# Activation transposes as DMAs in three of five passes, inverse roots on GpSimd, and one wait per down-weight piece

**Profiler page.** How to read it: one execution, slowest core, us unless ns; L and a number is a source line. 1 busy time by engine, 2 the same in 40 slices (tenths; PEclk the granted TensorE clock), 3 DMA queues, 4 the chain that set the end, 5 groups by cost and what they waited for, 6 DMA issues and landing times.

```text
span 2037.4 us, 28926 instructions; the slowest of 8 cores (2024.0 to 2037.4 us)
## 1 busy us (share of the span) xinstructions
PE 1945.6 (95%) x11072; PEld 1054.9 (52%) x11072; DVE 700.1 (34%) x1098; ACT 524.2 (26%) x575; POOL 368.0 (18%) x593
## 2 busy tenths in 40 slices
PE   3599999999999999999999999999999999999996
PEld 2488854455444444455444444445444444488852
DVE  5557233443431132353441222252421222131134
ACT  3676300553431000274342000053230000031101
POOL 5134310121312100121221200012111100032200
PEclk9799999999999999999999999999999999999998
DMA  7978986744466533674546643283466544299854
GB/s 203 303 235 299 366 314 218 275 166 148 164 225 221 184 143 112 217 262 173 172 159 234 221 166 147 94 306 131 160 206 212 191 155 149 79 350 393 290 218 164
DMA packets 87252, 429.22 MB, mean 211 GB/s; under 512 B 10192, under 2 KB 10192, under 8 KB 67024
## 3 DMA queue, kind: packets, MB, share of 16 engines
q0 software_dynamic: 74880, 342.39, 48.3%
q1 hardware_dynamic: 12240, 84.99, 12.2%
HBM read 225.76 MB, written 33.55 MB: 127 GB/s over the span
## 4 chain that ended last, share of the span: by engine, by line
PE 87%; DMA 5%; DVE 3%; ACT 2%; issue 2%; DVEq 0%; ACTq 0%; SPq 0%; POOLq 0%
PE ps L959 30%; PE ps L918 27%; PE ps L930 26%; DMA arena<-wg 4%; PE ps L788 2%; PE ps L805 2%; DVE arena L1053 1%; DMA arena<-wu 1%; PE ps L835 1%; PE ps L837 1%; ACT arena L687 0%; DMA arena<-uprev 0%; ACT L758 0%; ACT arena L649 0%; DVE arena L1177 0%
## 5 line engine op out<-in xcount | busy, mean ns | idle before, releaser
L918 PE MATMUL ps<-arena 128*128 128x512 bf16 (+1 forms) x3520 | 648.4, 338 | 10.8 <-DMA arena<-wg 7.8
L930 PE MATMUL ps<-arena 128*128 128x512 bf16 (+1 forms) x3520 | 646.5, 337 | 4.8 <-DMA arena<-wu 3.8
L959 PE MATMUL ps<-arena 128*128 128x512 bf16 x2816 | 608.6, 379 | 0.0
L918 PEld LDWEIGHTS ps<-arena 128*128 128x128 bf16 x3520 | 345.2, 98 | 280.6 <-issue 15.0
L930 PEld LDWEIGHTS ps<-arena 128*128 128x128 bf16 x3520 | 343.0, 98 | 265.9 <-issue 7.4
L959 PEld LDWEIGHTS ps<-arena 128*128 128x128 bf16 x2816 | 275.5, 98 | 331.9
L758 ACT ACTIVATE arena<-ps,arena 128x512 bf16<-128x512 f32 (+1 forms) x220 | 132.1, 601 | 1220.1 <-PE ps L918 1219.3
L1228 DVE SCALAR_TENSOR_TENSOR arena<-ps,arena 128x512 bf16<-128x512 f32 (+1 forms) x220 | 141.5, 643 | 769.1 <-PE ps L930 736.4
L513 POOL DMA_DIRECT2D arena<-wg x220 | 118.2, 537 | 677.6 <-PE ps L918 583.2
L1237 DVE TENSOR_SCALAR arena<-arena 128x5632 bf16<-128x5632 bf16 x76 | 123.8, 1629 | 317.9 <-DMA arena<-wd 317.9
L518 POOL DMA_DIRECT2D arena<-wu x220 | 121.1, 550 | 521.5 <-PE ps L930 516.6
(11 more groups left out here) (114 smaller groups left out, 613.1 us busy)
## 6 DMA issues: line engine op xcount, KB each, us to landing
arena<-wg POOLq DMA_DIRECT2D x220, 512.0 KB, 4.5
arena<-wu POOLq DMA_DIRECT2D x220, 512.0 KB, 4.0
arena<-wd POOLq DMA_DIRECT2D x76, 1408.0 KB, 6.0
arena<-uprev SPq DMA_DIRECT2D x16, 1024.0 KB, 9.0
arena<-u SPq DMA_DIRECT2D x16, 1024.0 KB, 13.3
x1sp<-arena SPq DMA_DIRECT2D x16, 1024.0 KB, 4.9
arena<-x1sp SPq DMA_DIRECT2D x16, 1024.0 KB, 10.7
out<-arena SPq DMA_DIRECT2D x16, 1024.0 KB, 8.0
```

Of the source, the lines that this page charges most:

```text
L918: mm = t.matmul(ffn_bank(p, 2 * hb)[:, 0:n_tok], wgb[b][:, kt * 128:(kt + 1) * 128], xnt[p % 2][:, kt * n_tok:(kt + 1) * n_tok], start=(kt ...
L930: mm = t.matmul(ffn_bank(p, 2 * hb + 1)[:, 0:n_tok], wub[b][:, kt * 128:(kt + 1) * 128], xnt[p % 2][:, kt * n_tok:(kt + 1) * n_tok], start ...
L959: mm = t.matmul(s2_bank_ap(p, dg, ti), Hbuf[:, hb * n_tok + ti * 128: hb * n_tok + (ti + 1) * 128], wdp[r][:, o * 512:(o + 1) * 512], star ...
```

**Old kernel.**

| | before |
|---|---|
| time, median of 3 (lowest to highest) | 2042.53 us (2040.91 to 2044.07) |
| profiled execution | 2039.08 us |
| its span on the slowest core | 2037.4 us |
| cores, shortest to longest span | 2024.0 to 2037.4 us |
| mean granted TensorE clock, all cores | 0.988 to 0.990 |
| busy TensorE / VectorE / ScalarE / GpSimd | 1945.6 / 700.1 / 524.2 / 368.0 us |
| chain that ended last: TensorE / DMA / VectorE / ScalarE | 87% / 5% / 3% / 2% |

**Reference program.**

```python
# x: (4, 4096, 2048) float32
y = ssm(layernorm(x))                       # scan over time, 32 complex states, plus D * input
x = x + layernorm(y)
g = silu(((wq_gate - 128) * s_gate) @ layernorm(x))
h = g * (((wq_up - 128) * s_up) @ layernorm(x))
x = x + layernorm(((wq_down - 128) * s_down) @ h)
def layernorm(x): return (x - mean(x)) / sqrt(var(x) + 1e-5)
```

**Modification.** In passes 2, 3 and 4 (counted from 0) the transposes on TensorE and the ScalarE copies after them are replaced by `dma_start_transpose` from SBUF to SBUF, one for each tile of 128 x 2,048 bf16, issued by SyncE among its other transfers. Passes 0 and 1 keep TensorE's. The slots of passes 2 to 4 are spaced differently. From pass 1 on the square root and the reciprocal become an addition and a power of -0.5 on GpSimd, which also issues the weights; pass 0 and the last normalization of the last pass keep the old form. Each of the four first down-weight pieces waits for the buffers in its own place only, and most of them are issued at other steps. In the diff, `QD` is the first pass that uses DMA transposes.

```diff
-FRONT = {4: (0, 1, 2, 3, 5, 6, 9, 10), 2: (0, 1, 2, 3)}
-BUS = {4: (5, 7, 10, 14), 2: (5, 7)}
-BACK = {4: (11, 15, 19, 23), 2: (11, 15)}
-LASTSLOT = {4: 32, 2: 24}
-OFF = (0, 4, 4, 4)
-WD0_ISSUE = ((33, 35, 37, 40), (36, 38, 40, 42), (36, 38, 40, 42),
-             (29, 32, 35, 38), ())
-WD0_CONV = ((38, 40, 42, 44), (39, 41, 43, 44), (39, 41, 43, 44),
-            (33, 36, 39, 42), ())
+FRONT = ((0, 1, 2, 3), (0, 1, 2, 3, 5, 6, 9, 10),
+         (0, 1, 3, 4, 6, 7, 10, 11), (0, 1, 3, 4, 6, 7, 10, 11),
+         (0, 1, 3, 4))
+BUS = ((5, 7), (5, 7, 10, 14), (6, 9, 12, 16), (6, 9, 12, 16), (6, 9))
+BACK = ((11, 15), (11, 15, 19, 23), (12, 16, 20, 24), (12, 16, 20, 24),
+        (12, 16))
+LASTSLOT = (24, 32, 34, 34, 26)
+QD = 2
+OFF = (0, 5, 5, 6)
+WD0_ISSUE = ((25, 29, 33, 37), (30, 33, 37, 40), (30, 33, 37, 40),
+             (31, 34, 37, 40), ())
+WD0_CONV = ((30, 34, 38, 42), (34, 37, 41, 44), (34, 37, 41, 44),
+            (35, 38, 41, 44), ())
...
-L4_APPLY = ((2, 3, 4, 5),) * 4 + ((2, 4, 11, 13),)
+L4_APPLY = ((2, 3, 5, 6),) * 4 + ((2, 4, 11, 13),)
...
+        def transpose_a(q, j):
+            fi = fi0(q) + j
+            blk = fi // 2
+            q_.wait_ge(a_app, fi + 1)
+            if blk >= 2:
+                q_.wait_ge(bu_mm, blk - 1)
+            if q >= 2 and j < 4:
+                q_.wait_ge(res_ok, OT[q - 2] + NO[q - 2])
+            q_.dma_start_transpose(
+                t1T[blk % 2].rearrange("p (k t) -> p k t", k=16)[
+                    :, :, (fi % 2) * 128:(fi % 2) * 128 + 128],
+                t1buf[fi % 2][:, :]).then_inc(t1t_in[fi % 4], 16)
+        def transpose_x(q, k):
+            q_.wait_ge(xn_ok, OT[q] + k + 1)
+            if k == 0 and q >= 2:
+                q_.wait_ge(res_ok, OT[q - 2] + NO[q - 2])
+            q_.dma_start_transpose(
+                xnt[q % 2][:, 0:16 * PASS[q]].rearrange(
+                    "p (k t) -> p k t", k=16)[
+                    :, :, k * 128:k * 128 + 128],
+                xnbuf[:, :]).then_inc(xnt_in, 16)
...
-            if p + 1 < NP:
+            if p + 1 < QD:
                 for j in range(4, 2 * NO[p + 1]):
                     u_tile(p + 1, j)
                 for k in range(NO[p + 1]):
                     x1_store(p + 1, k)
+            elif p + 1 < NP:
+                for j in range(2 * NO[p + 1]):
+                    if NO[p + 1] == 4 and j in (4, 5):
+                        u_tile(p + 1, j + 2)
+                    transpose_a(p + 1, j)
+                    if NO[p + 1] == 4 and j in (0, 1):
+                        u_tile(p + 1, j + 4)
+                for k in range(NO[p + 1]):
+                    x1_store(p + 1, k)
+                    transpose_x(p + 1, k)
             if p + 1 < NP:
...
+        def rsqrt(out, mid, var, n, done):
+            g.tensor_scalar(mid, var, EPS_LN, None, ALU.add).then_inc(p_ve,
+                                                                      1)
+            pve[0] += 1
+            g.wait_ge(p_ve, pve[0])
+            g.wait_ge(konst, 10)
+            g.tensor_tensor(out, mid, c_mh[:, 0:n], ALU.pow).then_inc(done,
+                                                                      1)
+        pve = [0]
+        def rsqrt_a(fi):
+            g.wait_ge(a_mv, fi + 1)
+            g.wait_ge(a_app, fi - 1)
+            rsqrt(rs_a[fi % 2], sd_a[fi % 2], mv_a[fi % 2][:, 1:2], 1, a_rs)
+        def rsqrt_y(go):
+            g.wait_ge(y_mv, go + 1)
+            g.wait_ge(x1_ok, go - 1)
+            rsqrt(rs_y[go % 2], sd_y[go % 2], mv_y[go % 2][:, 1:2], 1, y_rs)
+        def rsqrt_x(go):
+            g.wait_ge(x_mv, go + 1)
+            g.wait_ge(xn_ok, go - 1)
+            rsqrt(rs_x[go % 2], sd_x[go % 2], mv_x[go % 2][:, 1:2], 1, x_rs)
+        def rsqrt_4(p):
+            n = NO[p]
+            g.wait_ge(l4_mv, OT[p] + n)
+            if p >= 1:
+                g.wait_ge(l4_app, OT[p])
+            rsqrt(rs4[:, 0:n], sd4[:, 0:n],
+                  mv4.rearrange("p (t c) -> p t c", c=2)[:, 0:n, 1], n,
+                  l4_rs)
+        def roots(q, s):
+            for k in range(NO[q]):
+                if s == BACK[q][k] + 2:
+                    rsqrt_y(OT[q] + k)
+                if s == BACK[q][k] + 5:
+                    rsqrt_x(OT[q] + k)
+            for j in range(2 * NO[q]):
+                if s == FRONT[q][j]:
+                    rsqrt_a(fi0(q) + j)
...
+        def t1_free(q, j):
+            fi = fi0(q) + j
+            if q < QD:
+                g.wait_ge(tp_mm, 2 * tj["a", fi] + 2)
+            else:
+                g.wait_ge(t1t_in[fi % 4], t1t_count(fi))
+        def piece_free(q, r):
+            last = NO[q] - 1
+            k = min(r + 1, last)
+            g.wait_ge(xn_ok, OT[q] + k + 1)
+            for b in range(k + 1):
+                g.wait_ge(x1_out[b], 16 * scnt_at(q, b))
+            if r >= 1:
+                g.wait_ge(a_app, fi0(q) + 2 * NO[q])
+            if r >= 2:
+                t1_free(q, 2 * NO[q] - 2)
+                t1_free(q, 2 * NO[q] - 1)
+                g.wait_ge(skip_ok, OT[q] + NO[q] - NO[0])
+            if r == 3:
+                if q < QD:
+                    g.wait_ge(tp_mm, 2 * tj["x", OT[q] + last] + 2)
+                else:
+                    g.wait_ge(xnt_in, xnt_count(OT[q] + last))
...
+                if p >= 1 and hb == L4_ROOT:
+                    rsqrt_4(p - 1)
                 if p + 1 < NP:
                     s = hb - OFF[p]
+                    roots(p + 1, s)
                     for k in range(NO[p + 1]):
-                        at = (FRONT[NO[p + 1]][front_of(k)] + 3 if k < 2
-                              else BACK[NO[p + 1]][k - 2] + 5)
+                        at = (FRONT[p + 1][front_of(k)] + 3 if k < 2
+                              else BACK[p + 1][k - 2] + 5)
                         if s == at:
                             skip_term(OT[p + 1] + k)
                 for r in range(len(WD0_ISSUE[p])):
                     if hb != WD0_ISSUE[p][r]:
                         continue
-                    if r == 0:
-                        g.wait_ge(tp_mm, 2 * jobs_through(p + 1))
-                        g.wait_ge(xn_ok, OT[p + 1] + NO[p + 1])
-                        g.wait_ge(skip_ok, OT[p + 1] + NO[p + 1] - NO[0])
-                        for b in range(4):
-                            if scnt_at(p + 1, b):
-                                g.wait_ge(x1_out[b], 16 * scnt_at(p + 1, b))
+                    piece_free(p + 1, r)
                     down_piece(p, 0, r)
...
-                s_.wait_ge(tp_mm, 2 * tj["a", fi - 2] + 2)
+                if fi - 2 < fi0(QD):
+                    s_.wait_ge(tp_mm, 2 * tj["a", fi - 2] + 2)
+                else:
+                    s_.wait_ge(t1t_in[(fi - 2) % 4], t1t_count(fi - 2))
...
-            if go >= 1:
+            if 1 <= go <= OT[QD]:
                 s_.wait_ge(tp_mm, 2 * tj["x", go - 1] + 2)
+            elif go > OT[QD]:
+                s_.wait_ge(xnt_in, xnt_count(go - 1))
...
-            no, fr, bk = NO[q], FRONT[NO[q]], BACK[NO[q]]
+            no, fr, bk = NO[q], FRONT[q], BACK[q]
             if not late:
-                for j in range(2 * no):
-                    if s == fr[j] + 1:
-                        sqrt_a(fi0(q) + j)
-                for k in range(no):
-                    if s == bk[k] + 3:
-                        root_y(OT[q] + k)
-                    if s == bk[k] + 6:
-                        root_x(OT[q] + k)
                 for j in range(2 * no):
                     if s == fr[j] + 2:
                         apply_a(q, j)
                 for k in range(no):
                     if s == bk[k] + 7:
                         apply_x(OT[q] + k)
-            else:
+            elif q < QD:
                 for j in range(2 * no):
...
-                    if hb == L4_ROOT:
-                        l4_root(p - 1)
...
-            wait_evac(t, tj["a", 2 * blk + 1], 0)
-            wait_evac(t, tj["a", 2 * blk + 1], 1)
+            if q < QD:
+                wait_evac(t, tj["a", 2 * blk + 1], 0)
+                wait_evac(t, tj["a", 2 * blk + 1], 1)
+            else:
+                for fi in (2 * blk, 2 * blk + 1):
+                    t.wait_ge(t1t_in[fi % 4], t1t_count(fi))
...
-                for j in range(2 * no):
+                for j in range(2 * no if q < QD else 0):
                     if s == fr[j] + 3:
                         transposes(q, tj["a", fi0(q) + j],
...
-                    if s == bk[k] + 8:
+                    if s == bk[k] + 8 and q < QD:
...
-            wait_evac(t, jobs_through(p) - 1, 0)
-            wait_evac(t, jobs_through(p) - 1, 1)
+            if p < QD:
+                wait_evac(t, jobs_through(p) - 1, 0)
+                wait_evac(t, jobs_through(p) - 1, 1)
+            else:
+                t.wait_ge(xnt_in, xnt_count(OT[p] + NO[p] - 1))
...
-            v.wait_ge(a_sd, fi + 1)
-            if fi >= 2:
-                v.wait_ge(a_app, fi - 1)
```

(48 more changed lines are left out.)

**Forecast.** TensorE was taken to bound the three stretches where the change acts. Taking 30 x 0.89 = 26.7 us off it gave 2042.5 - 27 = 2016 us; with a little given back to late weights, 2018 us, range 2007 to 2050 us.

**Outcome.** Run time went down by 1.5%.

| | before | after |
|---|---|---|
| time, median | 2042.4 us | 2009.6 us |
| ratio, 95% interval | | 0.9846 (0.9832 to 0.9861) |
| profiled execution, its span | 2039.1, 2037.4 us | 2008.7, 2006.9 us |
| busy TensorE / VectorE / ScalarE / GpSimd | 1945.6 / 700.1 / 524.2 / 368.0 us | 1918.8 / 699.8 / 299.9 / 428.2 us |

The account below looks back on a forecast made before the run.

Parts of the forecast that it names:

- its largest term: Passes 2, 3 and 4: 30 tiles of sixteen transposes, 0.89 us each, leave TensorE's path, 26.7 us.
- The inverse roots and the ScalarE copies are off [the path]: Inserted-layer stretches: ScalarE busy 118.87 of 315 us; work taken off it gains only leftover waits, 0.9 to 4 us a stretch.
- three stretches with an inserted layer: Where the change acts: TensorE busy 314.07 of 315, 313.55 of 315 and 325.98 of 330 us, at granted clock 1.00.
- a little given back to late weights: Most of the gain arrives, a little lost to late weights: 2018 us expected, against the sum of 2016.
- The slack of 10.4 us: Gate weights, two buffers: may take three product blocks of 3.45 us; landing after 4.5 us leaves about 6 us spare.
- the way named as the strongest to the other side: Short-run transposes hold DMA engines, delaying weights or the apply: 2 to 3 us TensorE wait for each of 30, about 2090 us.
- The piece waits: Down-weight pieces' new waits and earlier loads: a few microseconds at most, since TensorE hardly waits at the stretches' ends.

**Why the prediction held, and which steps of it failed.**

The prediction was 2018 us with a range of 2007 to 2050, faster with a chance of 0.76; 2009.6 us were measured. The direction and the range held. The sum behind it was right in its largest term and wrong in two others, which partly cancelled: the inverse roots, put at nothing, gave 10.6 us, and the late weights, put at 2 us, took about 7. That the range held is in part luck: without what the late weights took back, the time would have lain below its lower end.

Where the time went shows in the lengths of four stretches, in each of which TensorE makes a pass's gate and up products while the layer of the next pass is inserted (from the first product, or the end of the down product before, to the first down product; us, mean of the cores in one profiled execution):

| stretch | before | inverse roots on GpSimd alone | all of the change but the DMA transposes | after |
|---|---|---|---|---|
| pass 0, none moved | 196.3 | 186.9 | 188.9 | 189.7 |
| pass 1, 12 tiles moved | 329.9 | 331.7 | 331.1 | 321.3 |
| pass 2, 12 tiles moved | 332.7 | 332.1 | 330.8 | 326.5 |
| pass 3, 6 tiles moved | 320.1 | 319.8 | 316.7 | 311.3 |

**The main cause.** Transposes in passes 2 to 4 were work on an engine that had hardly any idle time in their stretches (1.2 to 3.4 us each, mean of the cores). The prediction said: 30 tiles of 0.89 us, 26.7 us off TensorE, and a step that TensorE bounds gets shorter by what is taken off it. TensorE's busy time fell from 1945.6 to 1918.8 us, 26.8 us, and a kernel that made these transposes twice, all of them on TensorE, took 26.8 us longer than the one that made them once. With all transposes put back on TensorE and the rest of the change kept, the kernel took 2030.3 us (ratio 0.9944), so the DMA transposes bring 20.0 of the 31.5 us (with an uncertainty of about 5 us).

**The step that failed: "The inverse roots and the ScalarE copies are off [the path]".** For the copies of passes 2 to 4 nothing speaks against it: without them no stretch got shorter by more than its transposes had taken on TensorE, within 0.1 us. For the roots it is wrong. Moved alone to GpSimd, with nothing else of the change, they took the kernel to 2030.8 us (ratio 0.9948), 10.6 us, a third of the gain. The prediction spoke of three stretches with an inserted layer; there is a fourth, in the first pass. It read ScalarE's share where passes of 512 tokens run (118.87 busy of 315 us) and took it for all. The first pass has 256 tokens, so a step there is half as long, but a tile needs as much of ScalarE: 7.1 us, of which 2.6 us are two table loads, against 4.4 us of TensorE. There ScalarE sets the pace for some steps. With the roots moved for the layer in this pass only, the kernel took 2032.5 us (ratio 0.9942): the whole gain of the roots. With the roots on GpSimd but idle Sqrt activations back on ScalarE it took 2041.9 us (ratio 0.9986): ScalarE's own time was the cause, for most of the gain (three quarters of it by the ratio, all of it by pass 0's stretch, 196.9 us), and not the chain of engines through which the root went. In the passes of 512 tokens a step with its transposes lasts 2 x 3.45 + 0.89 = 7.8 us, longer than ScalarE's tile (7.1 us, and 0.2 more for the wider Silu), and the roots give nothing there.

The traces place this gain: the stretch of pass 0 is 9.4 us shorter with the roots moved, and the other three do not differ by 2 us. TensorE's idle time in it fell from 11.4 to 4.6 us. Most of the rest is its granted clock, 0.976 in the mean of this stretch before and 0.987 with the roots moved, which is worth 2.3 us: before, it fell 12 times on the eight cores to the lower of its two levels (1.2 and 2.4 GHz), for 3.4 us each time, during or shortly after a wait of TensorE of 2.2 to 2.7 us; with the roots moved it did not fall there.

The Trainium skill, in "ScalarE: Activation LUTs", section "What ACT_TABLE_LOAD costs", gives 1283 ns for a table load and about 1380 ns more for a drain at each switch. For the load this case's traces agree: 1283 ns is the mean of all loads, 61 of them in front of the Silu before, and one there after. The drain does not show: a load of 1.28 us at 96.24 us starts 0.02 us after the normalization before it ends, and the Silu behind it starts at 97.54 us.

**The term that was mis-sized: "a little given back to late weights".** The prediction put it at about 2 us (2016 to 2018). It is 26.8 - 20.0 = 6.8 us, with the uncertainty of the 20.0. Between the kernel with all transposes on TensorE and the kernel after, TensorE's idle time rose by 6.0 us (gaps over 0.25 us, mean of the cores, 59.4 to 65.4), and 4.5 us of it are waits for gate and up weights from 675 to 1180 us. While pass 3's input tiles are turned, weights land after 9.3 us and not 4. The slack of 10.4 us, worked out from three product blocks, was the right one to look at, and the way named as the strongest to the other side (transposes that hold the DMA engines until weights come late) is thus real. But it does not act on each tile: nearly all of it falls into the stretch of pass 2, which is 4.3 us shorter than without DMA transposes, for 10.7 us taken off TensorE. That of pass 1 gave 9.8 of 10.7 us, and that of pass 3 all of its 5.3.

What was missed is how heavy a transpose gets where the queues are full. SyncE's queue used 12.2% of 2037.4 us for 85.0 MB before, and 17.7% of 2006.9 us with 30 transposes: (355 - 249) / 30 = 3.6 us of the packet time of all 16 engines for each in the mean, where a plain 512 KB on that queue took about 1.5 us. The same sum gives about 2.9 us from 1330 to 1425 us, where four transposes cost nothing, and about 5.2 us from 865 to 960 us. In the second stretch the weights' packets took longer too, 2.0 and not 1.5 us for 512 KB. That the transposes' DMA load makes the weights late is read from the two traces and was not tested by a run of its own.

The Trainium skill says in "Advanced Engine Details and Errata", section "X-Bar Transpose (TRN2)", that transpose DMAs are as fast as regular ones. The measurement differs here: 3.6 us of packet time against 1.5 for a plain transfer in the mean, and 2.9 where the queues were least full, SBUF to SBUF into runs of 128 tokens; a transpose landed after 14.7 us in the median from 865 to 960 us.

**The piece waits** were put at a few microseconds at most. Alone they gave a ratio of 1.0007 (0.9997 to 1.0017), nothing. The new slots can be worth little either: the change without the DMA transposes (0.9944) and the roots alone (0.9948) do not differ beyond the noise. Between these two the stretch of pass 3 got 3.1 us shorter and that of pass 0 2.0 us longer; no run separates what caused either.

**What to carry to other kernels.**

Read whether an engine is off the path from the stage with the shortest steps, not from a busy share over long ones: work for a tile that does not shrink with the step (a normalization, table loads) can set the pace where steps are half as long, and an engine busy for 40% of a pass can hold up its first steps. What is taken off an engine that is hardly ever idle comes back one for one, as long as what replaces it holds nothing else up. If that is a DMA, it has to be priced in the packet time of the 16 DMA engines, not in bytes, and at the place where it runs: the same 12 transposes gave back 1 us in one pass and 6 us in the next.

**What was not expected of the hardware.**

The packets of a DMA transpose of 512 KB took 2.4 times as long as those of a plain transfer of that size (3.6 against 1.5 us of all 16 engines, in the mean), and a transpose of an input tile landed after 4.4 to 20.9 us on the slowest core. And a late weight can cost more than its wait. After 3.17 us of idle time the next block of 16 products took 5.16 instead of 3.62 us; the mean granted clock was 0.70 from 912.2 to 917.5 us and 1.00 from 900 to 909 and from 917.5 to 925. So the clock was at the lower of its two levels, 1.2 against 2.4 GHz, for a part of that block, and rose again while TensorE worked on. A block that had waited for 1.81 us, 33 us earlier, took 3.61 us and had no such price.
